# A vision transformer tower on one Trainium2 core: the attention pipeline's steps set one pair of images closer together

## The chip, the cores and the metric

The kernel runs on one core of a Trainium2 chip, as one program. The core has five engines that work at the same time and are tied together by semaphores: TensorE (PE in the profile) for matrix products and transposes, VectorE (DVE), ScalarE (ACT), GpSimd (POOL) and SyncE (SP), which here issues transfers. The metric is the device time of one execution in microseconds (us), lower being better. The kernel before took 1968.88 us, the median of three runs (1966.56 to 1971.59).

## The reference, cut to what matters

The reference is a small vision tower in float32: a tokenizer of 32 images into 64 tokens of 192 numbers, a class token put before them (65 tokens in all), then two softmax attentions, a mixture of experts, a state space layer and a gated mixture of experts. The change touches the two attentions. Each does this, with 12 heads of 16 numbers (the second is the same with its weights in one array):

```
q, k, v = proj(x, QW), proj(x, KW), proj(x, VW)        # (32, 12, 65, 16) each
scores = einsum('bhqd,bhkd->bhqk', q, k) / sqrt(16)
attn = softmax(scores, axis=-1)
out = einsum('bhqk,bhkd->bhqd', attn, v)
out = out.transpose(0, 2, 1, 3).reshape(b, s, 192) @ OW.T + OW_b
```

## The kernel before, in words

The tower is a row of stages, each with a barrier at its end. The attention function runs twice, with the tiles' names beginning with `at` the first time and `fa` the second. Each attention has three blocks: `prep` (norm, q, k and v), `images` (scores, softmax, product with v) and `last` (the output product). The change is in `images` alone.

`images` walks over 32 images in 16 pairs (`PAIRS`). The 64 first tokens of the two images of a pair fill 128 partitions as queries; the 65th token of all images (the "late" queries) is handled once, ahead of the pipeline, and mixed in per pair by one small copy. For a pair k there are these steps, with the short names that the prediction uses:

- S(k), PE, line 1676: 12 matmuls `kown` x `qT` into three banks of scores. It waits for sub(k-1), since there is one set of score banks.
- max(k) and sub(k), DVE, lines 1618 and 1621: the row maximum, and scores minus maximum, into `S`.
- exp(k), ACT, line 1654: exponential of `S` into `E`.
- sum(k) and recip(k), DVE, lines 1607 and 1610: row sums of `E` and their reciprocals `rs`.
- P(k), POOL, line 1596: `E` times `rs`, into `P`.
- T(k), PE, line 1702: 12 transposes of `P`, four to each of three banks.
- copies(k), ACT, line 1644: the three banks into `pT`, one instruction each.
- late(k), POOL, line 1592: the column of the 65th query, 24 numbers on 65 partitions, into the same `pT`.
- A(k), PE, line 1711: 12 matmuls of `v` with `pT`. It waits for all three copies, for late(k) and for sel(k-1).
- odd(k), ACT, line 1649, and sel(k), DVE, line 1614 (two instructions): the result's heads picked into `oT`.

The order of the work is written out by hand. Each engine has its own list of instructions, made by a loop over a step t; within a step it handles different pairs for different instructions, with n and m the pairs of the later ones. For instance PE in step t does S(t), T(t-3) and A(t-4). An engine takes its list in order: an instruction that waits for a semaphore holds back all behind it. `E`, `P`, `S`, `rs` and `pT` have two buffers each. In the profile each float32 matmul of S and A stands twice, so that S(k) has x24 there.

Of the kernel before, what the change touches and what calls it, by code (L numbers as in the profile page):

```python
# [12 lines left out]
AX_X = mybir.AxisListType.X  # L13
PARTS = 128
BANK = 512
# [17 lines left out]
def wait(eng, sem, n):  # L33

    if not isinstance(n, int) or n > 0:
        eng.wait_ge(sem, n)  # L36
# [1367 lines left out]
def attention(nc, name, src, raw, rows, known, stats, w, second, fetch=None):  # L1404
# [4 lines left out]
    with ExitStack() as ctx:  # L1409
# [148 lines left out]
        with ExitStack() as ctx2:  # L1558
# [26 lines left out]
            @block.gpsimd  # L1585
            def _(pool):
                for t in range(PAIRS + 3):
                    n, m = t - 2, t - 3
                    if 0 <= m < PAIRS:
                        pool.wait_ge(s["lT"], 1)  # L1590
                        wait(pool, s["av"], m - 1)
                        nc.gpsimd.tensor_copy(pT[m % 2][:, :, :, MAIN], lateP[:, 2 * m * SLOTS:2 * (m + 1) * SLOTS].rearrange("p (n s) -> p s n", n=2)).then_inc(s["late"], 1)
                    if 0 <= n < PAIRS:
                        pool.wait_ge(s["rs"], n + 1)
                        wait(pool, s["pt"], 3 * (n - 1))
                        nc.gpsimd.tensor_tensor(P[n % 2][:], E[n % 2][:], spread(rs[n % 2][:], 2, SEQ), ALU.mult).then_inc(s["p"], 1)

            @block.vector
            def _(dve):
                last = qT[:].rearrange("p g (i s) -> p g i s", s=SEQ)[:, :, :, MAIN]  # L1600
                nc.vector.tensor_tensor(lateq[:], spread(last, 3, HG), spread(spread(mask[:], 1, IMAGES), 1, 2), ALU.mult).then_inc(s["lq"], 1)
                for t in range(PAIRS + 5):
                    n, m = t - 2, t - 5
                    if 0 <= n < PAIRS:
                        dve.wait_ge(s["exp"], n + 1)
                        wait(dve, s["rs"], n)
                        nc.vector.reduce_sum(sums[:], E[n % 2][:], axis=AX_X).then_inc(s["sum"], 1)
                        dve.wait_ge(s["sum"], n + 1)
                        wait(dve, s["p"], n - 1)
                        nc.vector.reciprocal(rs[n % 2][:], sums[:]).then_inc(s["rs"], 1)  # L1610
                    if 0 <= m < PAIRS:
                        dve.wait_ge(s["odd"], m + 1)
                        for i in range(2):
                            last = nc.vector.scalar_tensor_tensor(oT[0:HALF, :, SEQ * (2 * m + i):SEQ * (2 * m + i + 1)], bA[:, i, :, 0, :], own[:, 0:1], odd[:, i, :, :], ALU.mult, ALU.add)
                        last.then_inc(s["sel"], 1)
# [12 lines left out]
                    if t == 2:  # L1628
                        dve.wait_ge(s["lexp"], 1)
                        nc.vector.reduce_sum(lsum[:], lE[:], axis=AX_X).then_inc(s["lsum"], 1)  # L1630
                        dve.wait_ge(s["lsum"], 1)
                        nc.vector.reciprocal(lrs[:], lsum[:]).then_inc(s["lrs"], 1)
                        dve.wait_ge(s["lrs"], 1)
                        nc.vector.tensor_tensor(lP[:], lE[:], spread(lrs[:], 2, SEQ), ALU.mult).then_inc(s["lp"], 1)

            @block.scalar
            def _(act):
                for t in range(PAIRS + 4):
                    n, m = t - 3, t - 4
                    if 0 <= n < PAIRS:  # L1640
                        wait(act, s["av"], n - 1)
                        for b in range(3):
                            act.wait_ge(s["pt"], 3 * n + b + 1)
                            nc.scalar.copy(pT[n % 2][:, 4 * b:4 * b + 4, :, 0:MAIN],
                                           ps[0:SEQ, (3 + b) * BANK:(4 + b) * BANK].rearrange("p (s n q) -> p s n q", n=2, q=MAIN)).then_inc(s["pts"], 1)
# [15 lines left out]
                    if t == 2:  # L1661
                        act.wait_ge(s["lback"], 1)
                        nc.scalar.copy(lateP[:], bL).then_inc(s["lT"], 1)

            @block.tensor
            def _(pe):
                for t in range(PAIRS + 4):
                    n, m = t - 3, t - 4
# [18 lines left out]
                    if t == 1:  # L1687
                        pe.wait_ge(s["lcol"], 1)
                        for b in range(LATE):
                            last = nc.tensor.transpose(bR[:, b, :], lateS[:, PARTS * b:PARTS * b + PARTS], ident[0:SEQ, 0:SEQ])  # L1690
                        last.then_inc(s["lrow"], 1)
                    if t == 2:
# [11 lines left out]
                    if 0 <= m < PAIRS:  # L1704
                        pe.wait_ge(s["pts"], 3 * (m + 1))
                        pe.wait_ge(s["late"], m + 1)
                        wait(pe, s["sel"], m)
                        for i in range(2):
                            for g in range(2):
                                for j in range(3):  # L1710
                                    last = nc.tensor.matmul(bA[32 * j:32 * j + 32, i, g, :, :], v[:, 2 * m + i, 32 * (3 * g + j):32 * (3 * g + j) + 32],
                                                            pT[m % 2][:, 4 * j + 2 * g:4 * j + 2 * g + 2, i, :], start=True, stop=True)
                        last.then_inc(s["av"], 1)
# [1212 lines left out]
```

## Time and profile before

| | before |
|---|---|
| median of 3 runs | 1968.88 us (1966.56 to 1971.59) |
| the profiled execution's own time | 1966.56 us |
| its span in the trace | 1964.8 us |
| `images` of the first attention, first S to last sel | 805.5 to 884.1 us |
| `images` of the second attention | 976.3 to 1055.0 us |
| PE busy over the whole span | 1634.4 us, 83% |
| DVE busy | 1070.3 us, 54% |
| ACT busy | 774.4 us, 39% |
| POOL busy | 737.5 us, 38% |

The span is what the trace covers; the time of the run has a little around it. The busy shares are means over stages that are very different, so the two `images` stages have to be looked at by themselves. Together they take 157 us, 8% of the span.

### The profile page before, as it was taken

Reading aid. Unit: us, or ns where it says so; the run is one execution under the profiler, and the core shown is the slowest. Engines: PE = TensorE matmul, PEld = TensorE weight load, DVE = VectorE, ACT = ScalarE, POOL = GpSimd, SP = SyncE. Lnnn points to the kernel's source line nnn. Section 1 sums busy time; section 2 is a strip of 40 time slices with the busy share of each in tenths; the row PEclk is TensorE's granted clock in tenths of the full one; section 3 lists DMA queues with packets and bytes.
Section 4 is the critical chain, followed back from the end, with each engine's and each line's share of the span. In section 5 each row is a group of like instructions: output and inputs, shape, how many; then the busy total and the mean of one; then the engine's idle time right before and its main releaser. Section 6 shows DMA issues by size and latency. Waiting matters only on the chain. (4 is left out here: it accounts for less than half of the span.)

```text
span 1964.8 us, 34671 instructions
## 1 busy us (share of the span) xinstructions
PE 1634.4 (83%) x11223; PEld 1272.7 (65%) x11224; DVE 1070.3 (54%) x3226; ACT 774.4 (39%) x1433; POOL 737.5 (38%) x680
## 2 busy tenths in 40 slices
PE   3889999959999948887988889996399477767997
PEld 2657777748888834775677879996276233366564
DVE  2678988856667514387276512121700599942332
ACT  0557777723555521372254421111355332324100
POOL 2556767621222204142433023332200399920232
PEclk9989999979999958797988779998599699957999
DMA  3244343323333122000000645552600766534110
GB/s 64 41 94 83 71 81 78 74 65 94 112 109 110 42 67 62 1 3 13 1 2 18 178 122 148 156 157 62 137 1 0 182 158 160 143 87 128 41 47 28
DMA packets 219419, 158.14 MB, mean 80 GB/s; under 512 B 116583, under 2 KB 196404, under 8 KB 218794
## 3 DMA queue, kind: packets, MB, share of 16 engines
q1 hardware_dynamic: 206405, 141.18, 29.2%
q0 software_dynamic: 6528, 14.19, 2.5%
q10 hardware_dynamic: 6374, 1.33, 0.4%
q8 instruction: 64, 1.05, 0.2%
q14 instruction: 48, 0.39, 0.1%
HBM read 106.05 MB, written 32.35 MB: 70 GB/s over the span
## 5 line engine op out<-in xcount | busy, mean ns | idle before, releaser
L2127 POOL TENSOR_TENSOR ssm_scan_prod<-ssm_scan_S,ssm_crep 128x1056 f32<-128x1056 f32 x48 | 159.4, 3320 | 146.0 <-DVE ssm_scan_S L2144 146.0
L1259 PE MATMUL a_psum<-a2w_W,a_hT 128*128 128x256 f32 (+1 forms) x640 | 150.9, 383 | 5.4 <-DVE a_z L1060 4.5
L755 PE MATMUL a_psum<-a_W,a_hT 126*128 126x256 f32 x512 | 135.6, 398 | 0.0
L1259 PEld LDWEIGHTS a_psum<-a2w_W,a_hT 128*128 128x128 f32 (+1 forms) x640 | 119.9, 192 | 21.2 <-issue 6.6
L2168 PE MATMUL ssm_scan_psum<-ssm_ST,ssm_EW 112*128 112x512 f32 (+1 forms) x288 | 106.8, 509 | 23.9 <-PEq L1879 21.3
L2698 PE MATMUL moe_tiles_psum<-moe_tiles_XT,moe_tiles_mine 96*128 96x128 f32 x960 | 119.1, 281 | 2.0 <-DMA moe_tiles_mine<-moe_W 2.0
L2698 PEld LDWEIGHTS moe_tiles_psum<-moe_tiles_XT,moe_tiles_mine 96*128 96x128 f32 x960 | 113.3, 195 | 5.1 <-DMA moe_tiles_mine<-moe_W 2.5
L2144 DVE TENSOR_TENSOR_SCAN ssm_scan_S<-ssm_scan_X,ssm_scan_psum 128x1056 f32<-128x1056 f32 x48 | 113.0, 2354 | 4.7 <-ACT ssm_scan_psum L2156 0.4
L2168 PEld LDWEIGHTS ssm_scan_psum<-ssm_ST,ssm_EW 112*128 112x128 f32 x288 | 52.8, 197 | 92.8 <-issue 71.6
L755 PEld LDWEIGHTS a_psum<-a_W,a_hT 126*128 126x128 f32 x512 | 91.3, 193 | 30.8 <-issue 21.8
L543 POOL TENSOR_TENSOR a_rstd<-a_rstd,a_mhalf 128x8 f32<-128x8 f32 x64 | 105.2, 1643 | 5.0
L2745 ACT ACTIVATE moe_tiles_GT<-moe_tiles_psum 128x512 f32<-128x512 f32 x80 | 39.1, 491 | 161.7 <-PE moe_tiles_psum L2698 123.4
L2790 DVE TENSOR_TENSOR moe_tiles_Y<-moe_tiles_psum,moe_B 128x192 f32<-128x192 f32 x40 | 14.3, 358 | 157.4 <-PE moe_tiles_psum L2682 157.4
L2156 ACT ACTIVATE ssm_scan_psum<-ssm_scan_psum 128x1056 f32<-128x1056 f32 x48 | 49.7, 1035 | 120.7 <-PE ssm_scan_psum L2168 120.7
L2725 PE MATMUL glu_tiles_psum<-glu_W,glu_tiles_XT 96*128 x192 | 84.3, 583 | 6.4 <-DVE glu_tiles_XT L2775 5.5
L2653 POOL DMA_INDIRECT ys<-moe_tiles_Y,moe_target x40 | 39.6, 990 | 129.9 <-DVE moe_tiles_Y L2790 123.6
L2682 PE MATMUL moe_tiles_psum<-moe_W,moe_tiles_GT 128*128 x480 | 84.5, 326 | 0.0
L2024 PE MATMUL ssm_mlp_psum<-ssm_mlp_xT,ssm_mlp_W 96*128 96x260 f32 (+3 forms) x352 | 80.7, 389 | 2.6 <-SPq L1930 2.6
L1017 POOL TENSOR_TENSOR a_yb<-a_y,a2w_b 128x256 f32<-128x256 f32 x16 | 11.6, 726 | 179.6 <-DVE a_O L1106 167.8
L563 POOL TENSOR_TENSOR a_yb<-a_y,a_b 128x512 f32<-128x512 f32 x32 | 40.8, 1276 | 96.9 <-DVE a_O L638 96.9
L2682 PEld LDWEIGHTS moe_tiles_psum<-moe_W,moe_tiles_GT 128*128 128x128 f32 x480 | 77.1, 190 | 0.0
L2024 PEld LDWEIGHTS ssm_mlp_psum<-ssm_mlp_xT,ssm_mlp_W 96*128 96x128 f32 (+3 forms) x352 | 66.2, 188 | 16.0 <-issue 2.9
(640 smaller groups left out, 3906.6 us busy)
## 6 DMA issues: line engine op xcount, KB each, us to landing
ssm_scan_grep<-gains SPq DMA_DIRECT2D x48, 528.0 KB, 4.7
moe_tiles_mine<-moe_W SPq DMA_DIRECT2D x40, 576.0 KB
a2w_X<-t SPq DMA_DIRECT2D x192, 96.0 KB
t<-a_O SPq DMA_DIRECT2D x128, 64.0 KB
xrows<-in_x SPq DMA_DIRECT2D x30, 192.0 KB
a_X<-xrows SPq DMA_DIRECT2D x60, 91.9 KB, 3.0
a_PX<-t SPq DMA_DIRECT2D x96, 48.0 KB
moe_raw_first<-in_L_ffn_w SPq DMA_DIRECT2D x8, 576.0 KB
```

Source lines behind the costliest of these rows:

```text
L543: nc.gpsimd.tensor_tensor(out[:], out[:], mhalf[:], ALU.pow).then_inc(s[done], 1)
L563: nc.gpsimd.tensor_tensor(yb[:], y[:], spread(b2[:], 1, tiles), ALU.add).then_inc(s["yb"], 1)
L755: last = nc.tensor.matmul(KQ[q][:, j, :], hT[0:MAIN, q, PARTS * j:PARTS * j + PARTS], W[0:MAIN, :], start=False, stop=True)
L1259: last = nc.tensor.matmul(KQ[:, j, :], hT[i % 2][0:rows, k, PARTS * j:PARTS * j + PARTS], W[0:rows, k, :], start=(k == 0), stop=(k == 4))
L2024: last = nc.tensor.matmul(ps[0:rows_, (n % 4) * BANK:(n % 4) * BANK + GROUP], W1[0:k, kb, c0:c0 + rows_], xT[0:k, kb, GROUP * g:GROUP * g ...
L2127: nc.gpsimd.tensor_tensor(prod[n % 2][:], S[n % 2][:], crep[:, cols], ALU.mult).then_inc(s_prod, 1)
L2144: nc.vector.tensor_tensor_scan(S[n % 2][:], X[n % 2][:], E[n % 2], 0.0, ALU.add, ALU.mult).then_inc(s_scan, 1)
L2156: nc.scalar.activation(E[n % 2], E[n % 2], ACT.Exp).then_inc(s_coef, 1)
L2168: last = nc.tensor.matmul(E[n % 2][:, a:b], EW[:, j, :], ST[:, j // (NCH // 2), HCOLS * h + a:HCOLS * h + b], start=True, stop=True)
L2682: last = nc.tensor.matmul(made(p), GT[p][0:w_, f, :], W2[0:w_, f, bass.ds(e, 1), :].rearrange("p a c -> p (a c)"), start=(f == 0), stop=(f ...
L2698: last = nc.tensor.matmul(hidT(1 - p, f, 1), mine[q][0:HALF + kb, kb, PARTS * f:PARTS * f + PARTS], XT[1 - p][0:HALF + kb, kb, :], start=( ...
L2725: last = nc.tensor.matmul(hid(c), XT[p][0:k, kb, :], W1[0:k, kb, bass.ds(e, 1), cut * c:cut * c + cut].rearrange("p a c -> p (a c)"), star ...
```

## The change

In each engine's loop the lag between the steps of a pair is changed, and the order of the parts within a step. PE does S(t), A(t-3) and T(t-2) in step t, where it did S(t), T(t-3) and A(t-4). POOL does P(t-1) and late(t-2), where it did late(t-3) and P(t-2). DVE does max(t), sub(t), sum(t-1), recip(t-1) and sel(t-3), where it did sum(t-2), recip(t-2), sel(t-5), max(t) and sub(t). ACT does odd(t-3), exp(t) and copies(t-2), where it did copies(t-3), odd(t-4) and exp(t). The loops are one or two steps shorter. No instruction, wait or buffer is added or taken away. The prediction names lines by their numbers before.

```diff
@@ -1584,35 +1584,23 @@
 
             @block.gpsimd
             def _(pool):
-                for t in range(PAIRS + 3):
-                    n, m = t - 2, t - 3
+                for t in range(PAIRS + 2):
+                    n, m = t - 1, t - 2
+                    if 0 <= n < PAIRS:
+                        pool.wait_ge(s["rs"], n + 1)
+                        wait(pool, s["pt"], 3 * (n - 1))
+                        nc.gpsimd.tensor_tensor(P[n % 2][:], E[n % 2][:], spread(rs[n % 2][:], 2, SEQ), ALU.mult).then_inc(s["p"], 1)
                     if 0 <= m < PAIRS:
                         pool.wait_ge(s["lT"], 1)
                         wait(pool, s["av"], m - 1)
                         nc.gpsimd.tensor_copy(pT[m % 2][:, :, :, MAIN], lateP[:, 2 * m * SLOTS:2 * (m + 1) * SLOTS].rearrange("p (n s) -> p s n", n=2)).then_inc(s["late"], 1)
-                    if 0 <= n < PAIRS:
-                        pool.wait_ge(s["rs"], n + 1)
-                        wait(pool, s["pt"], 3 * (n - 1))
-                        nc.gpsimd.tensor_tensor(P[n % 2][:], E[n % 2][:], spread(rs[n % 2][:], 2, SEQ), ALU.mult).then_inc(s["p"], 1)
 
             @block.vector
             def _(dve):
                 last = qT[:].rearrange("p g (i s) -> p g i s", s=SEQ)[:, :, :, MAIN]
                 nc.vector.tensor_tensor(lateq[:], spread(last, 3, HG), spread(spread(mask[:], 1, IMAGES), 1, 2), ALU.mult).then_inc(s["lq"], 1)
-                for t in range(PAIRS + 5):
-                    n, m = t - 2, t - 5
-                    if 0 <= n < PAIRS:
-                        dve.wait_ge(s["exp"], n + 1)
-                        wait(dve, s["rs"], n)
-                        nc.vector.reduce_sum(sums[:], E[n % 2][:], axis=AX_X).then_inc(s["sum"], 1)
-                        dve.wait_ge(s["sum"], n + 1)
-                        wait(dve, s["p"], n - 1)
-                        nc.vector.reciprocal(rs[n % 2][:], sums[:]).then_inc(s["rs"], 1)
-                    if 0 <= m < PAIRS:
-                        dve.wait_ge(s["odd"], m + 1)
-                        for i in range(2):
-                            last = nc.vector.scalar_tensor_tensor(oT[0:HALF, :, SEQ * (2 * m + i):SEQ * (2 * m + i + 1)], bA[:, i, :, 0, :], own[:, 0:1], odd[:, i, :, :], ALU.mult, ALU.add)
-                        last.then_inc(s["sel"], 1)
+                for t in range(PAIRS + 3):
+                    n, m = t - 1, t - 3
                     if t < PAIRS:
                         dve.wait_ge(s["sc"], t + 1)
                         nc.vector.reduce_max(mx[:].rearrange("p (j x) -> p j x", j=3), bS, axis=AX_X).then_inc(s["mx"], 1)
@@ -1632,17 +1620,23 @@
                         nc.vector.reciprocal(lrs[:], lsum[:]).then_inc(s["lrs"], 1)
                         dve.wait_ge(s["lrs"], 1)
                         nc.vector.tensor_tensor(lP[:], lE[:], spread(lrs[:], 2, SEQ), ALU.mult).then_inc(s["lp"], 1)
+                    if 0 <= n < PAIRS:
+                        dve.wait_ge(s["exp"], n + 1)
+                        wait(dve, s["rs"], n)
+                        nc.vector.reduce_sum(sums[:], E[n % 2][:], axis=AX_X).then_inc(s["sum"], 1)
+                        dve.wait_ge(s["sum"], n + 1)
+                        wait(dve, s["p"], n - 1)
+                        nc.vector.reciprocal(rs[n % 2][:], sums[:]).then_inc(s["rs"], 1)
+                    if 0 <= m < PAIRS:
+                        dve.wait_ge(s["odd"], m + 1)
+                        for i in range(2):
+                            last = nc.vector.scalar_tensor_tensor(oT[0:HALF, :, SEQ * (2 * m + i):SEQ * (2 * m + i + 1)], bA[:, i, :, 0, :], own[:, 0:1], odd[:, i, :, :], ALU.mult, ALU.add)
+                        last.then_inc(s["sel"], 1)
 
             @block.scalar
             def _(act):
-                for t in range(PAIRS + 4):
-                    n, m = t - 3, t - 4
-                    if 0 <= n < PAIRS:
-                        wait(act, s["av"], n - 1)
-                        for b in range(3):
-                            act.wait_ge(s["pt"], 3 * n + b + 1)
-                            nc.scalar.copy(pT[n % 2][:, 4 * b:4 * b + 4, :, 0:MAIN],
-                                           ps[0:SEQ, (3 + b) * BANK:(4 + b) * BANK].rearrange("p (s n q) -> p s n q", n=2, q=MAIN)).then_inc(s["pts"], 1)
+                for t in range(PAIRS + 3):
+                    n, m = t - 2, t - 3
                     if 0 <= m < PAIRS:
                         act.wait_ge(s["av"], m + 1)
                         wait(act, s["sel"], m)
@@ -1661,11 +1655,17 @@
                     if t == 2:
                         act.wait_ge(s["lback"], 1)
                         nc.scalar.copy(lateP[:], bL).then_inc(s["lT"], 1)
+                    if 0 <= n < PAIRS:
+                        wait(act, s["av"], n - 1)
+                        for b in range(3):
+                            act.wait_ge(s["pt"], 3 * n + b + 1)
+                            nc.scalar.copy(pT[n % 2][:, 4 * b:4 * b + 4, :, 0:MAIN],
+                                           ps[0:SEQ, (3 + b) * BANK:(4 + b) * BANK].rearrange("p (s n q) -> p s n q", n=2, q=MAIN)).then_inc(s["pts"], 1)
 
             @block.tensor
             def _(pe):
-                for t in range(PAIRS + 4):
-                    n, m = t - 3, t - 4
+                for t in range(PAIRS + 3):
+                    n, m = t - 2, t - 3
                     if t < PAIRS:
                         wait(pe, s["sub"], t)
                         for g in range(2):
@@ -1689,6 +1689,16 @@
                         for b in range(LATE):
                             last = nc.tensor.transpose(bR[:, b, :], lateS[:, PARTS * b:PARTS * b + PARTS], ident[0:SEQ, 0:SEQ])
                         last.then_inc(s["lrow"], 1)
+                    if 0 <= m < PAIRS:
+                        pe.wait_ge(s["pts"], 3 * (m + 1))
+                        pe.wait_ge(s["late"], m + 1)
+                        wait(pe, s["sel"], m)
+                        for i in range(2):
+                            for g in range(2):
+                                for j in range(3):
+                                    last = nc.tensor.matmul(bA[32 * j:32 * j + 32, i, g, :, :], v[:, 2 * m + i, 32 * (3 * g + j):32 * (3 * g + j) + 32],
+                                                            pT[m % 2][:, 4 * j + 2 * g:4 * j + 2 * g + 2, i, :], start=True, stop=True)
+                        last.then_inc(s["av"], 1)
                     if t == 2:
                         pe.wait_ge(s["lp"], 1)
                         for b in range(LATE):
@@ -1701,16 +1711,6 @@
                             for x in range(4):
                                 last = nc.tensor.transpose(ps[0:SEQ, (3 + b) * BANK + PARTS * x:(3 + b) * BANK + PARTS * x + PARTS], P[n % 2][:, 4 * b + x, :], ident[:])
                             last.then_inc(s["pt"], 1)
-                    if 0 <= m < PAIRS:
-                        pe.wait_ge(s["pts"], 3 * (m + 1))
-                        pe.wait_ge(s["late"], m + 1)
-                        wait(pe, s["sel"], m)
-                        for i in range(2):
-                            for g in range(2):
-                                for j in range(3):
-                                    last = nc.tensor.matmul(bA[32 * j:32 * j + 32, i, g, :, :], v[:, 2 * m + i, 32 * (3 * g + j):32 * (3 * g + j) + 32],
-                                                            pT[m % 2][:, 4 * j + 2 * g:4 * j + 2 * g + 2, i, :], start=True, stop=True)
-                        last.then_inc(s["av"], 1)
 
 
         with ExitStack() as ctx2:
```

PE's list at the beginning of `images`, from the third S on, before (lateS and lP belong to the 65th queries; 1676 is S, 1702 is T, 1711 is A):

```order
L1676 MATMUL at_images_psum<-at_kown,at_qT 64x130 x12
L1695 MATMUL at_images_psum<-at_ident,at_images_lP 65x128 x3
L1676 MATMUL at_images_psum<-at_kown,at_qT 64x130 x12
L1702 MATMUL at_images_psum<-at_ident,at_images_P 65x128 x12
L1676 MATMUL at_images_psum<-at_kown,at_qT 64x130 x12
L1702 MATMUL at_images_psum<-at_ident,at_images_P 65x128 x12
L1711 MATMUL at_images_psum<-at_images_pT,at_v 32x130 x12
L1676 MATMUL at_images_psum<-at_kown,at_qT 64x130 x12
```

The same place in the changed kernel, where 1712 is T and 1699 is A:

```order
L1676 MATMUL at_images_psum<-at_kown,at_qT 64x130 x12
L1705 MATMUL at_images_psum<-at_ident,at_images_lP 65x128 x3
L1712 MATMUL at_images_psum<-at_ident,at_images_P 65x128 x12
L1676 MATMUL at_images_psum<-at_kown,at_qT 64x130 x12
L1699 MATMUL at_images_psum<-at_images_pT,at_v 32x130 x12
L1712 MATMUL at_images_psum<-at_ident,at_images_P 65x128 x12
L1676 MATMUL at_images_psum<-at_kown,at_qT 64x130 x12
L1699 MATMUL at_images_psum<-at_images_pT,at_v 32x130 x12
```

T(0) stood behind S(3) and now stands ahead of it; from there on the order S, T, A has become S, A, T.

POOL's list at the beginning of `images` before (1596 is P, 1592 is late):

```order
L1596 TENSOR_TENSOR at_images_P<-at_images_E,at_images_rs 128x780
L1592 COPY at_images_pT<-at_images_lateP 65x24
L1596 TENSOR_TENSOR at_images_P<-at_images_E,at_images_rs 128x780
L1592 COPY at_images_pT<-at_images_lateP 65x24
L1596 TENSOR_TENSOR at_images_P<-at_images_E,at_images_rs 128x780
```

The same place in the changed kernel (now 1592 is P and 1596 is late):

```order
L1592 TENSOR_TENSOR at_images_P<-at_images_E,at_images_rs 128x780 x2
L1596 COPY at_images_pT<-at_images_lateP 65x24
L1592 TENSOR_TENSOR at_images_P<-at_images_E,at_images_rs 128x780
L1596 COPY at_images_pT<-at_images_lateP 65x24
L1592 TENSOR_TENSOR at_images_P<-at_images_E,at_images_rs 128x780
```

The copy late(0) stood between P(0) and P(1) and now stands behind P(1), and so on for every pair.

## Rows read from the trace of the kernel before

**Rows 1.** Busy us by stretch: PE, PEld, DVE, ACT, POOL, PEclk, DMA, GB/s.
```profile
836.20:871.90 35.70, 33.13 (x627) 26.73 (x628) 34.97 (x62) 28.98 (x53) 17.97 (x21) 1.00 0.01 3
1007.00:1042.70 35.70, 33.12 (x627) 26.73 (x628) 34.98 (x62) 28.98 (x53) 17.96 (x21) 1.00 0.01 3
```

**Rows 2.** Timeline, mid-stage: start, length, engine, line, out<-in, idle before and releaser.
```profile
850.68 0.97 DVE L1621 TENSOR_TENSOR at_images_S<-at_images_psum,at_images_mx 128x780 f32<-128x780 f32 x1
...
851.57 0.96 DVE L1607 TENSOR_REDUCE at_images_sums<-at_images_E 128x12 f32<-128x780 f32 x1
...
851.70 0.69 PE L1676 MATMUL at_images_psum<-at_kown,at_qT 32*64 32x130 f32 x24 [0.28 <-DVE at_images_S L1621]
...
852.32 1.52 PE L1702 MATMUL at_images_psum<-at_ident,at_images_P 128*65 128x128 f32 x12
...
852.55 0.23 DVE L1610 RECIPROCAL at_images_rs<-at_images_sums 128x12 f32<-128x12 f32 x1
...
852.86 1.49 POOL L1596 TENSOR_TENSOR at_images_P<-at_images_E,at_images_rs 128x780 f32<-128x780 f32 x1 [1.06 <-DVE at_images_rs L1610]
...
853.07 1.55 ACT L1644 COPY at_images_pT<-at_images_psum 65x512 f32<-65x512 f32 x3 [0.38 <-PE at_images_psum L1702]
...
853.16 0.96 DVE L1618 TENSOR_REDUCE at_images_mx<-at_images_psum 128x12 f32<-128x780 f32 x1
...
853.78 1.11 PE L1711 MATMUL at_images_psum<-at_images_pT,at_v 65*32 65x130 f32 x24
...
854.15 0.97 DVE L1621 TENSOR_TENSOR at_images_S<-at_images_psum,at_images_mx 128x780 f32<-128x780 f32 x1
...
854.95 0.47 ACT L1649 ACTIVATE at_images_odd<-at_images_psum,at_own 96x260 f32<-96x260 f32 x1 [0.33 <-PE at_images_psum L1711]
...
855.32 0.84 ACT L1654 ACTIVATE at_images_E<-at_images_S 128x780 f32<-128x780 f32 x1
```

**Rows 3.** Timeline, the beginning of the first images stage.
```profile
824.48 1.49 POOL L1596 TENSOR_TENSOR at_images_P<-at_images_E,at_images_rs 128x780 f32<-128x780 f32 x1 [35.26 <-DVE at_images_rs L1610]
...
827.97 1.16 PE L1676 MATMUL at_images_psum<-at_kown,at_qT 32*64 32x130 f32 x24
...
828.79 1.48 POOL L1596 TENSOR_TENSOR at_images_P<-at_images_E,at_images_rs 128x780 f32<-128x780 f32 x1
...
829.06 2.54 PE L1702 MATMUL at_images_psum<-at_ident,at_images_P 128*65 128x128 f32 x12
...
829.22 0.97 DVE L1618 TENSOR_REDUCE at_images_mx<-at_images_psum 128x12 f32<-128x780 f32 x1 [0.99 <-PE at_images_psum L1676]
...
830.23 0.22 POOL L1592 COPY at_images_pT<-at_images_lateP 65x24 f32<-65x24 f32 x1
...
831.53 0.69 PE L1676 MATMUL at_images_psum<-at_kown,at_qT 32*64 32x130 f32 x24
...
832.12 0.85 ACT L1654 ACTIVATE at_images_E<-at_images_S 128x780 f32<-128x780 f32 x1
...
832.88 1.54 ACT L1644 COPY at_images_pT<-at_images_psum 65x512 f32<-65x512 f32 x3
```

**Rows 4.** Timeline, the end of the first images stage.
```profile
870.51 0.96 DVE L1618 TENSOR_REDUCE at_images_mx<-at_images_psum 128x12 f32<-128x780 f32 x1
...
876.70 1.11 PE L1711 MATMUL at_images_psum<-at_images_pT,at_v 65*32 65x130 f32 x24
...
877.74 1.52 PE L1702 MATMUL at_images_psum<-at_ident,at_images_P 128*65 128x128 f32 x12
...
882.96 0.47 ACT L1649 ACTIVATE at_images_odd<-at_images_psum,at_own 96x260 f32<-96x260 f32 x1 [2.13 <-PE at_images_psum L1711]
...
883.47 0.61 DVE L1614 SCALAR_TENSOR_TENSOR at_oT<-at_images_psum,at_own,at_images_odd 96x130 f32<-96x130 f32 x2 [2.00 <-ACT at_images_odd L1649]
```

**Rows 5.** Busy us by stretch, two stretches of other stages (columns as in rows 1).
```profile
455.00:460.00 5.00, 3.98 (x25) 3.56 (x26) 4.96 (x13) 2.77 (x6) 0.00 (x0) 1.00 0.07 17
700.00:705.00 5.00, 3.83 (x12) 2.84 (x12) 0.43 (x1) 0.47 (x1) 0.00 (x0) 0.50 0.22 61
```

## The prediction, made before the changed kernel ran

> **What bounds the kernel now.** I read the views in this order: the page's busy shares, the table of stretches over the two attention stages, the timeline of one steady period, and then its beginning and its end. The change touches only the per-pair pipeline of attention, which runs twice (layers "at" and "fa"). The reader should first see in [rows 1] that the two layers are twins: over 35.7 us in mid-stage DVE is busy 34.97 and 34.98 us, PE 33.13 and 33.12, ACT 28.98 in both, POOL 17.97 and 17.96, and PE's granted clock is 1.00. So I work one layer out and double it. DVE at 98% is the bound; DMA is 1% and plays no part.
>
> I write S(k) for the scores of pair k (PE), max(k), sub(k), sum(k), recip(k), sel(k) for the DVE steps, exp(k), copies(k), odd(k) for ACT, P(k) and late(k) for POOL, and T(k), A(k) for the transposes and the product with v on PE. In [rows 2] one period goes from sub at 850.68 to sub at 854.15, 3.47 us, and DVE has no idle bracket in it: sub, sum, recip, sel and max stand back to back. Others have brackets: PE waits 0.28 us for DVE's S at 851.70, POOL 1.06 us for recip at 852.86, ACT 0.38 at 853.07. Whatever lies beside DVE costs nothing as long as no other chain takes longer than 3.47 us a pair.
>
> **What the change does to the order.** On DVE the cyclic order stays: max, sub, sum, recip, sel; after sub(t) comes sum(t-1) before and now. Only sel moves, from pair t-4 to pair t-3 behind sub(t). DVE's own work is the same, so the floor stays 3.47 us a pair; nothing is removed from the engine that bounds. The other engines change more:
> - PE: before S(k+3), T(k), A(k-1), S(k+4). Now S(k+2), A(k-1), T(k), S(k+3). T(k) and A(k-1) both stand ahead of a score product that they used to follow.
> - POOL: before late(k-1), P(k). Now P(k), late(k-1). late(k-1), which A(k-1) waits for, is queued behind P(k), which needs recip(k).
> - ACT: the cyclic order stays odd, exp(t), copies(t-2); odd moves from pair t-4 to t-3.
>
> No instruction is added. What is added is waiting, since each of these queues is strictly in order here.
>
> **The cost, step by step.** I follow one chain, start to start, all from rows: recip(k) to P(k) 0.31 (852.55 to 852.86); P(k) to late(k-1) on POOL 1.44 (828.79 to 830.23); late(k-1) to A(k-1) 0.30 (0.22 for the copy plus a hop of 0.08, which is what recip to P takes beyond recip's 0.23); A(k-1) to T(k) 1.04 (876.70 to 877.74); T(k) to S(k+3) 1.46 (the 12 transposes before A in 852.32 to 853.78); S(k+3) to max(k+3) 0.77 (0.69 for S and a hop of 0.08; at 827.97 it is 1.16 and 0.09); max to sub 0.99 (853.16 to 854.15); sub(k+3) to sum(k+2) 0.89; sum to recip(k+2) 0.98 [rows 2 to 4]. The sum is 8.18 us, and it arrives at recip(k+2): a closed loop over two pairs, 4.09 us a pair against DVE's 3.47. In the old order the same chain does not close so soon: late is ahead of P and falls out, and T(k) is followed by A(k-1) and S(k+4), so it goes 0.31 + 1.57 + 1.46 + 1.11 (A's length) + 0.77 + 0.99 + 0.89 + 0.98 = 8.08 us over three pairs, 2.7 a pair, well hidden; 1.57 is P's 1.49 and a hop. That is the slack that the old lag paid for.
>
> The term-by-term sum for one layer:
> 1. First difference. At 827.97 PE would start S(3) [rows 3]. Now T(0) goes first, and P(0) has been ready since 824.48 + 1.49. PE is still at the low clock there, where T to the next S takes 2.47 us (829.06 to 831.53). So S(3) and max(3) come 2.47 us later: **+2.47**.
> 2. max(3) to max(15) is 12 pairs, six turns of the loop: 6 x 8.18 = 49.08 us. The trace has 829.22 to 870.51 [rows 3, 4], 41.29 us: **+7.79**.
> 3. The end. From max(15): 0.99 + 0.89 + 0.98 + 0.31 + 1.44 + 0.30 to A(13) = 4.91; A(13) to T(14) 1.04; T(14) to A(14) now has the copies between: first copy 0.75 after T starts (852.32 to 853.07), three copies 1.55, hop 0.06 = 2.36; again 1.04 and 2.36 to A(15); then 1.17 to odd (853.78 to 854.95), 0.51 to sel and 0.61 for it: 14.00 us. The trace has 870.51 to 883.47 + 0.61, 13.57 us: **+0.43**. A stage with one step fewer in its drain would be expected to end earlier; here it does not, because A(k) now waits right behind T(k) and the copies are no longer beside anything.
>
> One layer: +10.69 us, both: +21.4 us. The profiled execution took 1966.56 us (1.76 us of it outside its span of 1964.8), so the sum is 1988.0 us, and I forecast 1988. The median of the three runs, 1968.88, is 2.3 us above the profiled one; from it the same sum would be 1990.
>
> **Costs the trace does not show.** late to A: nothing waits for late in the old order. Bounds: 0.22 (the copy alone) and 0.45 (twice the copy's time); I take 0.30. T to S at full clock: 1.46, as when A follows, and at most T's own length and a hop, 1.52 + 0.06 = 1.58. A to T: 1.04 to A's 1.11. Together the loop lies between 8.10 and 8.52, which is -1 to +4 us over 12 turns. Term 1 would be 1.46 and not 2.47 if the clock had risen by then, -2 us over both layers. Term 3 and the overlaps on ACT may be off by 2 us either way in each layer (my estimate). So 7 us less and 8 us more, 1981 to 1996, bound the forecast's own case.
>
> The clock. PE would be used for 0.69 + 1.52 + 1.11 = 3.32 us of every 4.09, 81%, against 3.32 of 3.47 now. A stretch with PE busy 3.98 of 5 us, nearly that share, runs at a granted 1.00 (2.4 GHz); one with 3.83 of 5 at the low clock stays at 0.50 (1.2 GHz) [rows 5]; at the stage's beginning PE goes from 1.16 us for an S and 2.54 for a T to 0.69 for an S at 831.53, after it had been at work almost without a break [rows 3]. I take 1.00 in mid-stage: the row at full clock is the nearer one, and at the low clock PE would be busy without a break, as it was before it climbed. The Trainium skill, "TensorE: Matmul & The Clock Gate", section on the HAM clock gate, says that the gate sets the clock from how busy the engine has recently been, so a less busy PE risks the low level; that is a rival below.
>
> **The rivals.**
> - *Only ACT and PE close the loop.* Within one pair A(m) to odd(m) 1.17, exp 0.37 later, copies 0.76 later (832.12 to 832.88), the three copies 1.55 and 0.06 to A(m+1): 3.91 us. It decides if the POOL loop is shorter than 7.82, say because late slips in somewhere I do not see. Then 12 x 3.91 = 46.9, and a layer costs 2.47 + 5.6 + 0.4 = 8.5: 1983.6 us.
> - *The clock drops.* At the low level T costs 1.01 more, S to max 1.25 instead of 0.77 (827.97 to 829.22), A perhaps 0.7 more (by the ratio of S, 1.16 to 0.69): 2.2 us a turn, 12 turns, +26: 2014 us. For it: the low clock at the stage's beginning. Against it: the 3.98 of 5 stretch.
> - *DVE still bounds, and the drain is a step shorter (faster).* If the loop were below 2 x 3.47 = 6.94 us, every pair would keep 3.47 and the last pair would leave one slot earlier, 3.47 us in each layer: 1959.6 us. The point from which it decides is 1.24 us below my loop, nearly the whole of P. For it: DVE is the only engine at 98%. Against it: nine start-to-start rows.
> - *No change.* late and A fall out of the loop: 0.31 + 1.57 + 1.46 + 0.77 + 0.99 + 0.89 + 0.98 = 6.97, 3.49 a pair, DVE's own pace. Only term 1 stays: 1971.5 us. It needs both the POOL and the ACT chain to be wrong.
> - That the order would not reach the chip is excluded: each engine's list of instructions is written out by hand and shows the new order.
>
> **Numbers.** Forecast 0.80; ACT and PE loop 0.07; clock 0.05; faster 0.05; no change 0.03. About 0.3%, 6 us, is what a measurement of this kernel can tell from no change. Slower by more than that: 0.80 + 0.07 + 0.05 = 0.92; same 0.03; faster 0.05. The range takes the first two cases with their bounds and 2 us of spread between runs at either side: 1979 to 1998.
>
> **What would show it.** In the profile after: max to max 8.2 us for two pairs, perhaps unevenly split; DVE down from 98% to about 83% in mid-stage (its 3.40 busy us of 4.09) with idle brackets ahead of max named PE S; A waiting for POOL's late copy or ACT's copies; T directly before S; POOL's late copy right behind P; max(3) some 2.5 us later than before; an unchanged 3.47 us would refute it, and so would DVE brackets that name ACT's odd or exp. I would also be wrong if PE showed less than 1.00 in mid-stage, or if the two layers differed.

## The result and the profile after

The changed kernel took 1993.83 us (median of four runs, 1989.57 to 2006.29) against 1967.72 us for the kernel before beside it (1963.96 to 1971.59). The ratio is 1.0152, with a 95% interval of 1.0119 to 1.0184: slower by about 26 us. The forecast was 1988 us, 20 us slower, and the range 1979 to 1998. The profiled execution took 1992.39 us with a span of 1990.7 us, 25.9 us longer than the span before. The median of four is at the low end of what this kernel does: all 35 runs of it on record lie between 1988.10 and 2010.60 us with a median of 1996.04, which is inside the forecast's range too.

In these rows of the timeline after, mid-stage of the first attention, the columns are start, length, engine, line, tiles, and in brackets the idle time before and its releaser. Line 1592 is now P, 1596 late, 1699 A, 1712 T, 1606 max, 1609 sub, 1626 sum, 1629 recip, 1633 sel, 1643 odd, 1648 exp, 1662 the copies.

```profile
848.62 1.49 POOL L1592 TENSOR_TENSOR at_images_P<-at_images_E,at_images_rs 128x780 f32<-128x780 f32 x1 [3.08 <-DVE at_images_rs L1629]
849.30 0.97 DVE L1606 TENSOR_REDUCE at_images_mx<-at_images_psum 128x12 f32<-128x780 f32 x1 [0.30 <-PE at_images_psum L1676]
850.06 0.22 POOL L1596 COPY at_images_pT<-at_images_lateP 65x24 f32<-65x24 f32 x1
850.38 1.10 PE L1699 MATMUL at_images_psum<-at_images_pT,at_v 65*32 65x130 f32 x24 [1.17 <-POOL at_images_pT L1596]
851.41 1.53 PE L1712 MATMUL at_images_psum<-at_ident,at_images_P 128*65 128x128 f32 x12
...
852.87 0.69 PE L1676 MATMUL at_images_psum<-at_kown,at_qT 32*64 32x130 f32 x24
853.64 0.97 DVE L1606 TENSOR_REDUCE at_images_mx<-at_images_psum 128x12 f32<-128x780 f32 x1 [0.78 <-PE at_images_psum L1676]
...
854.25 1.10 PE L1699 MATMUL at_images_psum<-at_images_pT,at_v 65*32 65x130 f32 x24 [0.69 <-ACT at_images_pT L1662]
854.65 0.97 DVE L1609 TENSOR_TENSOR at_images_S<-at_images_psum,at_images_mx 128x780 f32<-128x780 f32 x1
...
855.54 0.95 DVE L1626 TENSOR_REDUCE at_images_sums<-at_images_E 128x12 f32<-128x780 f32 x1
...
856.52 0.23 DVE L1629 RECIPROCAL at_images_rs<-at_images_sums 128x12 f32<-128x12 f32 x1
...
856.83 1.49 POOL L1592 TENSOR_TENSOR at_images_P<-at_images_E,at_images_rs 128x780 f32<-128x780 f32 x1 [2.69 <-DVE at_images_rs L1629]
857.51 0.97 DVE L1606 TENSOR_REDUCE at_images_mx<-at_images_psum 128x12 f32<-128x780 f32 x1 [0.30 <-PE at_images_psum L1676]
```

The reader should walk the loop of the prediction through these rows, from P at 848.62 to P at 856.83. P to late is 1.44, late to A 0.32, A to T 1.03, T to S 1.46, S to max 0.77, max to sub 1.01, sub to sum 0.89, sum to recip 0.98, recip to P 0.31. Together they are 8.21 us for two pairs, where [rows 2] shows 3.47 for one. DVE, which had no idle bracket there, now has one ahead of every max, and it names PE's S. A waits in turn for POOL's late copy and for ACT's copies. max comes after 4.34 and then 3.87 us.

That rate is not held everywhere. This is the beginning of the same stage, which answers to [rows 3]:

```profile
823.86 2.77 PE L1712 MATMUL at_images_psum<-at_ident,at_images_P 128*65 128x128 f32 x12
...
826.55 1.10 PE L1676 MATMUL at_images_psum<-at_kown,at_qT 32*64 32x130 f32 x24
...
827.75 0.97 DVE L1606 TENSOR_REDUCE at_images_mx<-at_images_psum 128x12 f32<-128x780 f32 x1 [3.51 <-PE at_images_psum L1676]
...
832.70 1.10 PE L1699 MATMUL at_images_psum<-at_images_pT,at_v 65*32 65x130 f32 x24 [1.94 <-POOL at_images_pT L1596]
...
833.73 2.32 PE L1712 MATMUL at_images_psum<-at_ident,at_images_P 128*65 128x128 f32 x12
...
835.98 1.16 PE L1676 MATMUL at_images_psum<-at_kown,at_qT 32*64 32x130 f32 x24
...
837.23 0.97 DVE L1606 TENSOR_REDUCE at_images_mx<-at_images_psum 128x12 f32<-128x780 f32 x1 [2.26 <-PE at_images_psum L1676]
```

T(0) at 823.86 now stands ahead of S(3), and max(3) is at 827.75. After a wait of 1.94 us at 832.70 the T that begins at 833.73 takes 2.32 instead of 1.52 us and the S behind it 1.16 instead of 0.69: the granted clock has gone from 1.00 to 0.50 in the middle of the stage. The table of stretches shows where (columns: us, busy us and instructions of PE, PEld, DVE, ACT and POOL, granted clock, DMA share, GB/s; the first two rows are of the first attention, the last two of the second):

```profile
834.00:838.00 4.00, 4.00 (x54) 3.26 (x55) 1.68 (x5) 2.60 (x5) 1.66 (x2) 0.57 0.00 0
842.00:866.00 24.00, 19.04 (x360) 15.42 (x360) 20.13 (x36) 15.67 (x30) 9.32 (x12) 1.00 0.01 2
1016.00:1020.00 4.00, 4.00 (x60) 3.05 (x59) 1.91 (x3) 1.95 (x4) 0.94 (x2) 0.67 0.01 4
1032.00:1048.00 16.00, 14.06 (x201) 11.65 (x194) 11.00 (x20) 9.16 (x17) 4.97 (x6) 0.79 0.01 2
```

In the row at 842, DVE is busy 20.13 of 24 us, 84%, where it had 98% in [rows 1], and the clock is full. A turn is here the time over two pairs, from max(3) to max(5) and so on, six in each attention. The falls come in one turn of the first attention and three of the second. Such a turn takes 9.4 to 9.8 us instead of 8.21.

Where the 25.9 us of the span went, from the starts of max and the last sel in both traces:

| | first attention, before and after | second attention, before and after |
|---|---|---|
| max(0) to max(1), over the 65th queries' matmuls | 14.33, 12.62 | 14.43, 12.58 |
| max(1) to max(3) | 8.60, 11.12 | 8.60, 11.16 |
| max(3) to max(15) | 41.29, 50.52 | 41.19, 53.48 |
| max(15) to the stage's end | 13.57, 13.99 | 13.68, 13.99 |
| the whole stage, from the first S, 0.76 or 0.77 us ahead of max(0) | 78.55, 89.01 | 78.67, 91.98 |

The first line is not the change's doing: that block ran partly at the low clock in all profiles and took 12.0 to 14.6 us in all kernels that keep it in one piece. The two stages account for 10.46 + 13.31 = 23.8 us, and 2.1 us lie outside them: the first S comes 2.3 us earlier than before (803.25 instead of 805.53), the stretch between the two stages is 0.4 us shorter, and the one behind the second is 4.8 us longer, which no run explains. In the twelve profiles of this case the first S stands anywhere from 797.4 to 805.8 us, though nothing ahead of it was changed. So a few us between two spans mean little, and the steps within the stages are the better measure.

### The profile page after: what moved, and what is told of

It is laid out like the page before. It is cut to its first block and busy times, and to the rows that moved or that the text cites. A ratio compares the mean times of both kernels' runs of the same rounds, so it can differ in the third digit from the quotient of the medians.

```text
span 1990.7 us, 34671 instructions
## 1 busy us (share of the span) xinstructions
PE 1636.8 (82%) x11223; PEld 1275.7 (64%) x11224; DVE 1073.0 (54%) x3226; ACT 772.7 (39%) x1433; POOL 735.2 (37%) x680
```

## The experiments

### The late copy's place on POOL

The theory was that late(k-1) behind P(k) is what closes the loop. One edit to the changed kernel:

```diff
-    P(t-1)                    # POOL, step t
-    late(t-2)
+    late(t-2)
+    P(t-1)
```

> The changed kernel with one edit: POOL does late(t-2) ahead of P(t-1) again. Theory (the loop recip(k), P(k), late(k-1), A(k-1), T(k), S(k+3), max, sub, sum, recip(k+2)): late falls out of it and the next loop, A(m) 1.17 to odd, 0.37 to exp, 0.76 to the copies, 1.55 and 0.06 to A(m+1), takes over: 3.90 us a pair, 7.8 for two instead of 8.21, A waits for ACT's copies only. Some 3 us less in each layer: about 1982 to 1988 us, ratio about 1.009. Rival (late's place is of no account, T on the path between P and S is what costs): two pairs stay at 8.21 us and the ratio at 1.013 to 1.015.

It took 1980.15 us, ratio 1.0071 (1.0047 to 1.0095), about half of the changed kernel's loss. Timeline of this kernel, mid-stage:

```profile
850.66 0.97 DVE L1606 TENSOR_REDUCE at_images_mx<-at_images_psum 128x12 f32<-128x780 f32 x1 [0.31 <-PE at_images_psum L1676]
851.26 1.11 PE L1699 MATMUL at_images_psum<-at_images_pT,at_v 65*32 65x130 f32 x24 [0.69 <-ACT at_images_pT L1662]
...
852.43 0.47 ACT L1643 ACTIVATE at_images_odd<-at_images_psum,at_own 96x260 f32<-96x260 f32 x1 [1.22 <-PE at_images_psum L1699]
...
852.81 0.84 ACT L1648 ACTIVATE at_images_E<-at_images_S 128x780 f32<-128x780 f32 x1
...
853.55 1.54 ACT L1662 COPY at_images_pT<-at_images_psum 65x512 f32<-65x512 f32 x3
...
854.53 0.97 DVE L1606 TENSOR_REDUCE at_images_mx<-at_images_psum 128x12 f32<-128x780 f32 x1 [0.31 <-PE at_images_psum L1676]
855.14 1.11 PE L1699 MATMUL at_images_psum<-at_images_pT,at_v 65*32 65x130 f32 x24 [0.70 <-ACT at_images_pT L1662]
```

A to A is 3.88 us, all pairs alike, by the second loop that the prediction had named as a rival: 1.17 to odd, 0.38 to exp, 0.74 to the copies, 1.59 to the next A. Two pairs take 7.75 us. So late's place was worth 8.21 - 7.75 = 0.46 us in each two pairs, and behind the first loop a second one stands ready. The time came out a little below what I expected (1982 to 1988 us), and the clock has a part in that: in mid-stage it did not fall at all in this profile. Only the first turn of the first attention is long, 8.73 us, and it begins in the low clock of the stage's beginning (0.50 from 826.2 to 830.0). One step of 4.14 us, where the new pace sets in, stands in both attentions. The span is 12.3 us shorter than the changed kernel's, and the twelve turns give 9.9 of it: 5.5 from the loop, and 4.4 from the clock.

The same exchange at the old lag, one edit to the kernel before:

```diff
-    late(t-3)                 # POOL, step t
-    P(t-2)
+    P(t-2)
+    late(t-3)
```

> The kernel before with one edit: POOL does P(t-2) ahead of late(t-3), all else as before. Theory: at the old lag A(k-1) comes so late that the copy is done before it; the chain closes over three pairs with 6.8 us, so 3.47 us a pair stays and the time too (1968 us, within 0.3%). Rival (late behind P delays A at any lag): more than 3.47 us a pair, up to 0.6 more.

A single run gave 1959.03 us, inside what the kernel before did beside it (1954.85 to 1971.36), with 6.94 us for two pairs from max(5) on. An order on POOL that costs 0.46 us at the short lag costs nothing at the long one.

### A's place and A's lag on PE

One edit to the kernel before, all lags kept:

```diff
 S(t)                          # PE, step t
-T(t-3)
-A(t-4)
+A(t-4)
+T(t-3)
```

> The kernel before with one edit: PE does A(t-4) ahead of T(t-3) in step t, all lags as before. Theory (the loss comes from the order on PE, which puts a pair's A, T and what ACT and DVE do behind them in series): A(m) 1.04, T(m+1) 0.75, copies about 1.5, odd(m) 0.51, sel(m) 0.60, A(m+1) close a loop within one pair of 4.37 us, 8.7 to 8.8 for two, although every lag is the old one; some 15 us more in each layer, 1998 to 2006 us, ratio about 1.016 to 1.02. Rival (the shorter lag between the steps of a pair is what costs, and order at the old lag is free): 3.47 us a pair and no change of the time, 1968 us.

It took 2036.41 us, ratio 1.0362 (1.0325 to 1.0399), 71 us more than before and twice what the theory gave (1998 to 2006 us). The rival fell, since no lag was changed; but the theory had missed half of the cost. Timeline of PE in this kernel, where 1704 is A, 1712 T and 1614 sel:

```profile
852.56 1.10 PE L1704 MATMUL at_images_psum<-at_images_pT,at_v 65*32 65x130 f32 x24 [0.69 <-DVE at_oT L1614]
853.59 1.53 PE L1712 MATMUL at_images_psum<-at_ident,at_images_P 128*65 128x128 f32 x12
855.05 0.69 PE L1676 MATMUL at_images_psum<-at_kown,at_qT 32*64 32x130 f32 x24
857.05 1.10 PE L1704 MATMUL at_images_psum<-at_images_pT,at_v 65*32 65x130 f32 x24 [1.32 <-DVE at_oT L1614]
...
868.68 1.95 PE L1704 MATMUL at_images_psum<-at_images_pT,at_v 65*32 65x130 f32 x24 [0.70 <-DVE at_oT L1614]
870.56 2.82 PE L1712 MATMUL at_images_psum<-at_ident,at_images_P 128*65 128x128 f32 x12
873.32 1.16 PE L1676 MATMUL at_images_psum<-at_kown,at_qT 32*64 32x130 f32 x24
```

From A to A it is 4.49 us at the full clock, near the 4.37 that was worked out, and A waits for sel as it should. But in the lower rows a T takes 2.82 us, and A to A is 6.49 us (868.68 to 875.17). So at the low clock the loop is 2 us longer. To tell cause from company, the same kernel with small matmuls in PE's wait:

```diff
 S(t)                          # PE, step t
+12 x matmul 32x32 by 130      # into partitions 96 to 127 of three banks, result not used
 A(t-4)
```

> The kernel with A ahead of T on PE at the old lags, plus twelve of the small matmuls in each pair between S(t) and A(t-4), where PE waits for sel. They add work that the result does not use. Theory (that kernel took 36 us more than the 4.4 us loop accounts for because half of its pairs ran at granted clock 0.50): with the clock kept up every pair takes 4.4 to 4.5 us, 8.8 to 9.0 for two, 1995 to 2008 us, ratio 1.016 to 1.022 against 1.036. Rival (the loop itself is longer than worked out, the clock follows and does not cause): the filler brings nothing and the ratio stays at 1.03 or above.

It took 2005.14 us, ratio 1.0216 (1.0177 to 1.0255), 31 us less with more work on PE. From the second turn on, two pairs take 8.97 to 8.99 us in both layers, and this stretch of it is at full clock:

```profile
830.00:885.00 55.00, 49.85 (x984) 40.49 (x981) 41.23 (x72) 31.70 (x60) 20.82 (x25) 1.00 0.01 3
```

So order alone, with the old lags, costs 2% here. The filler, which keeps the clock up, takes another 1.5% away. Not all of this can be put down to the clock in the two stages: they took 113.45 and 97.57 us without the filler and 95.64 each with it, 19.7 of the 33.6 us between the two spans. Of the rest, 5.9 us lie ahead of the first S, where the kernels are the same, and 8.4 us behind the second stage, which stays open.

The opposite test gives A its slack back and keeps the rest of the change. Edit to the changed kernel:

```diff
-PE A(t-3)   ACT odd(t-3)   DVE sel(t-3)
+PE A(t-4)   ACT odd(t-4)   DVE sel(t-4)
```

> The changed kernel with A, odd and sel one pair later, A(t-4), odd(t-4), sel(t-4); T(t-2), copies(t-2), P(t-1), late(t-2) stay as changed. Theory: late(k-1) and the copies are then done long before A needs them, the loop is P(k), T(k), S(k+3) alone, 6.97 us for two pairs, and DVE bounds again at 3.47 to 3.49 us a pair. What stays is T(0) ahead of S(3), about 2 us in each layer: 1970 to 1973 us, ratio 1.001 to 1.003. Rival (T right behind P and ahead of S costs by itself, whatever A does): over 8 us for two pairs and a ratio above 1.01.

It took 1967.79 us, ratio 1.0021 (1.0001 to 1.0042): 13 of the change's 15 parts in a thousand are gone. The ratio is in the expected range; the time is below it, as the kernel before was at 1965.09 us beside it. Timeline of DVE and PE in this kernel:

```profile
849.65 0.97 DVE L1606 TENSOR_REDUCE at_images_mx<-at_images_psum 128x12 f32<-128x780 f32 x1
...
850.89 1.53 PE L1712 MATMUL at_images_psum<-at_ident,at_images_P 128*65 128x128 f32 x12
...
852.35 0.69 PE L1676 MATMUL at_images_psum<-at_kown,at_qT 32*64 32x130 f32 x24
...
853.13 0.96 DVE L1606 TENSOR_REDUCE at_images_mx<-at_images_psum 128x12 f32<-128x780 f32 x1
```

max to max is 3.48, the two-pair turns are 6.96 and 6.97 us (worked out: 6.97), and max has no bracket although T still stands directly ahead of S. That T stands directly ahead of S is free in the steady state. That A stands ahead of T is not in itself what costs, as it does so in this kernel too. What differs is what PE has between T(k) and A(k): a single S in the changed kernel and in the one with A(t-4) ahead of T(t-3), but S, A, T and S here, and A, S and T in the kernel before. With only an S between them A stands and waits: for POOL's late copy and ACT's copies in the first of these kernels, for DVE's sel in the second.

### The clock

The changed kernel's waits on PE were filled with work that changes nothing else:

```diff
 S(t)                          # PE, step t
+6 x matmul 32x32 by 130       # as above; 12 in the second kernel
 A(t-3)
```

> The changed kernel plus six small matmuls in each pair (32 columns of qT by 130 of kown, into partitions 96 to 127 of three banks that nothing reads) between S(t) and A(t-3) on PE, where PE waits 0.7 and 1.2 us in turn. They add work that the result does not use, and should fit in the wait. Theory (the part of the loss above the loop's 8.21 us for two pairs, 1.4 and 4.4 us in the two layers of the profile, is TensorE's granted clock falling to 0.50 because it waits; more work in the wait keeps it up): 8.2 us for each two pairs in both layers, mid-stage clock 1.00 throughout, 1983 to 1988 us, ratio about 1.010 to 1.011 against 1.0152, and runs nearer to each other. Rival (the excess comes from elsewhere, the clock's falls have nothing to do with PE's waits): the ratio stays at 1.015 and there are still turns of 9.4 us and more.

1985.12 us, ratio 1.0102 (1.0075 to 1.0129). The table of stretches of this kernel, the last row being the second attention:

```profile
834.00:838.00 4.00, 3.62 (x72) 2.86 (x72) 3.50 (x6) 2.53 (x6) 1.57 (x3) 1.00 0.01 4
842.00:866.00 24.00, 21.83 (x420) 17.25 (x408) 20.59 (x35) 15.30 (x30) 9.32 (x12) 1.00 0.01 3
1006.00:1060.00 54.00, 48.24 (x924) 37.91 (x918) 45.47 (x79) 34.57 (x65) 22.55 (x27) 1.00 0.01 3
```

All twelve turns of the two layers take 8.20 to 8.22 us, and the clock falls in none of them. The loop is as long as before, only the falls are gone. That the runs come nearer to each other did not happen (1975.84 to 1993.34).

> As fill, with twelve of the small matmuls in each pair. Theory: the clock stays up, but the filler is now about as long as the shorter of PE's two waits, so A may start some 0.1 to 0.3 us later in every other pair: 8.2 to 8.6 us for two pairs, ratio 1.010 to 1.015. Rival (the clock is not helped by the filler): turns of 9.4 us and more remain and the ratio is above 1.015.

1979.40 us, ratio 1.0080 (1.0057 to 1.0103), with turns of 8.23 to 8.25 us, so a longer filler costs 0.04 us a turn. The time is below the expected ratio of 1.010 to 1.015 and below that of the shorter filler. The stages do not explain it, and the intervals overlap.

Since the intervals of the changed kernel and of the filler kernel touched, both were run again side by side:

> The changed kernel once more, beside the one with six small matmuls a pair on the same chip. Theory (clock falls in PE's waits): its ratio is 0.003 to 0.006 above that of the kernel with the filler, and its profile has turns of more than 9 us where the granted clock is below 1.00. Rival: the two agree within 0.002.

> The changed kernel with six small matmuls a pair in PE's wait, once more, beside the changed kernel on the same chip. Theory: ratio 1.009 to 1.011, 8.2 us for two pairs in both layers. Rival: same ratio as the changed kernel within 0.002.

The changed kernel: 1995.90 us, ratio 1.0162 (1.0132 to 1.0192), five turns of 9.5 to 9.8 us in its profile, and an end of 15.33 instead of 13.99 us in the first layer. With the filler: 1986.51 us, ratio 1.0121 (1.0089 to 1.0153), a little above the 1.009 to 1.011 that I expected, and all turns 8.20 to 8.22 us. The difference was 8.7 us in the first pair of series (1993.83 to 1985.12) and 9.4 us in the second. The intervals of the ratios still overlap at their edges. But the twelve runs with the filler lie between 1975.84 and 1994.39 us with a median of 1985.70, against 1996.04 for the 35 without it, and in the profiles the low clock took 5.5 and 8.2 us of the changed kernel's two stages and nothing in mid-stage with the filler. That the clock costs the changed kernel time is shown; its size comes out between 5.5 and 10 us by these ways of counting.

The second profile of the changed kernel also tests whether a long wait is what brings a fall. These are PE's rows at two places in its second attention:

```profile
1060.20 1.10 PE L1699 MATMUL fa_images_psum<-fa_images_pT,fa_v 65*32 65x130 f32 x24 [1.17 <-POOL fa_images_pT L1596]
1061.23 2.36 PE L1712 MATMUL fa_images_psum<-fa_ident,fa_images_P 128*65 128x128 f32 x12
...
1069.71 1.10 PE L1699 MATMUL fa_images_psum<-fa_images_pT,fa_v 65*32 65x130 f32 x24 [2.31 <-POOL fa_images_pT L1596]
1070.74 1.52 PE L1712 MATMUL fa_images_psum<-fa_ident,fa_images_P 128*65 128x128 f32 x12
```

A wait of 1.17 us is followed by a T at the low clock, and one of 2.31 us by a T at full clock. Over both profiles there are ten falls: five behind a wait of 1.94 us (every such wait), two behind 1.79 and 1.80, three behind the regular 1.17. The longest, 2.31 us, brought none. So the length of the last wait does not decide alone.

### An attempt at a faster kernel

DVE is idle for some 12 us at each stage's beginning while PE works through the 65th queries.

```diff
 S(0)                          # PE
-64 matmuls of the 65th queries, S(1), S(2)
+22 of them, S(1), 22, S(2), 20; what follows from them in steps 2 to 4
-late(t-3), P(t-2)             # POOL
+P(t-2), late(t-3)
```

> A kernel meant to beat both: the order and lags of before (POOL with P ahead of late), and the 64 small matmuls for the 65th queries, which keep PE 11 to 13 us between S(0) and S(1), split into three pieces behind S(0), S(1) and S(2); the steps that follow from them one to two steps later. DVE, which bounds, gets pairs 1 and 2 while they run. From the rows: DVE has 12.35 us idle before max(1) in before; three pairs' max and sub fit into it, but sum and P of the first pairs now meet the later steps of the 65th queries, and A(0) has to wait for these. I expect 2.5 to 4 us less in each layer, 3.47 us a pair in mid-stage as before: 1957 to 1963 us, ratio 0.996 to 0.998. Rival (the beginning is not on the path, since the 65th queries must be through PE before A(0) in any case): no gain, ratio 1.000.

1961.00 us, ratio 0.9986 (0.9968 to 1.0004). This is not told apart from no change, and by the ratio less than expected (0.996 to 0.998). The timeline of POOL shows where the gain went:

```profile
815.38 1.49 POOL L1592 TENSOR_TENSOR at_images_P<-at_images_E,at_images_rs 128x780 f32<-128x780 f32 x1 [4.52 <-DVE at_images_rs L1610]
...
824.40 0.22 POOL L1596 COPY at_images_pT<-at_images_lateP 65x24 f32<-65x24 f32 x1 [7.54 <-ACT at_images_lateP L1663]
824.57 1.48 POOL L1592 TENSOR_TENSOR at_images_P<-at_images_E,at_images_rs 128x780 f32<-128x780 f32 x1
```

max(3) comes 16.4 us after max(0) instead of 22.9, but then POOL's queue stands for 7.54 us before late(0), which needs the last step of the 65th queries, with P(2) behind it. In this profile the next turns take 10.88 us in the first layer, and 12.19 and 8.29 in the second. The stages took 76.1 and 79.1 us, against 78.55 and 78.67 before. No kernel here is clearly faster than the kernel before.

## Why the prediction was right, and where it was short

- *DVE bounds before, the new loop of 8.18 us for two pairs bounds after.* Right: 8.21 us, step by step within 0.02 us of the rows. late to A, for which no row existed, was 0.32 (taken as 0.30, bounds 0.22 and 0.45). That the loop causes the loss, and does not only accompany it, is shown by the two kernels that take parts out of it: 7.75 without late, 6.97 without A.
- *Term 1, T(0) ahead of S(3), +2.47 us a layer.* max(1) to max(3) grew by 2.52 and 2.56.
- *Term 2, six turns, +7.79 us a layer.* This is the term that was mis-sized. It measured +9.23 and +12.29. Six turns at 8.21 would be 49.26 us, +7.97 against 41.29; the other 1.3 and 4.2 us are turns at the low clock. The step that failed is "I take 1.00 in mid-stage". The argument for it used a single stretch of another stage with nearly the same share of PE time [rows 5]. The mean share is indeed held at full clock for long (842 to 866), but three of the four falls come right after a wait of 1.94 us on PE (832.70, 1013.57 and 1041.04), longer than the regular 1.17 and 0.69, and a mean hides such waits; the fourth comes after a regular wait of 1.17 us (1031.22). The second profile has falls behind both kinds of wait and none behind its longest. That more work in PE's waits removes the falls is shown; what decides among the turns stays open. The rule of the Trainium skill, "TensorE: Matmul & The Clock Gate", section on the HAM clock gate, that recent activity sets the clock, had spoken for the rival, and the trace sides with it in 4 of 12 turns.
- *Term 3, the end, +0.43 us.* +0.42 and +0.31: right, including that a pipeline with fewer steps does not end sooner.
- *The clock as a rival at 0.05, all turns, +26 us.* Neither right nor wrong as put: it came in part, in 4 turns of 12, and in 5 of 12 in the second profile. It should have been a term of the sum with a share of the turns, not a case of its own.
- *The ACT and PE loop as a rival.* It was there, one layer below, as the kernel with late ahead of P shows (3.88 a pair; worked out 3.91).
- *Faster, a step less in the drain.* It fell, as 3.47 us was not held. *No change*: its figure, 3.49 a pair, is what the kernel with A one pair later does.
- *What would show it.* Two of the signs of being wrong came: a granted clock below 1.00 in mid-stage, and two layers that differ, by 3 us. Both are the clock. The signs of the loop came as told: 8.21 us for two pairs, unevenly split, DVE at 84% where I said about 83%, and the brackets of DVE and of A.
- In sum, 21.4 us was worked out. 25.9 us was measured in the span: the loop, the beginning and the end gave 16.0 + 5.1 + 0.7 = 21.8, the low clock 5.5, the block of the 65th queries -3.6 and places outside the stages 2.1 (rounded). That the sum came so near is in part luck: the block of the 65th queries, with the same matmuls in both kernels, happened to be 3.6 us shorter in the profile after, and hid most of what the low clock cost.

## What to carry to other kernels

Where engines take their lists in order, write the loop of waits down start to start and divide by the number of pairs over which it closes: shortening a lag removes no work, and it lowers that number (here from three to two: 8.08 us worked out for the old order, 8.21 measured for the new). Look then for the next loop, since one edit uncovers it (8.21, then 7.75). If the lag must be short, give the slack to the step with the longest way back to itself, here A with what ACT and DVE do behind it.

## What was not expected of the hardware

- A TensorE that waits 0.7 and 1.2 us in turn and is busy 19.04 of 24 us kept the granted clock 1.00 (2.4 GHz) for that stretch, but in the same kernel the clock fell in four turns, three of them after a wait of 1.94 us and one after 1.17 us, and such a turn cost 1.2 to 1.6 us. In the kernel with A ahead of T the low clock lengthened the time from one A to the next from 4.49 to 6.49 us, and the granted clock was 0.50 from 860 to 870 us although PE was busy 8.61 of these 10 us.
- Work that nobody needs made a kernel faster: twelve small matmuls a pair took 31 us off the kernel with A ahead of T (2036.41 to 2005.14 us), and six a pair some 9 us off the changed one (8.7 and 9.4 us).
